# Attention on one core: value matmuls in runs of four steps, five transposed-probability buffers, another order of projections

## The edit

Value matmuls are done in runs of four steps: at step 0 of a phase the last four of the phase before, and at step 4 (of the phases with eight steps) the first four. Each query head has five `pt` buffers; 24 steps of a head are no multiple of five, so the first four steps of a head wait for one more finished value step (`turned_wait`). In step 4 the score tiles stand ahead of the run, in step 0 behind it. The projections with `n % 4` of 0 and 1 are now the keys, at steps 2 and 3 of the short phases (the second into bank 2, which belongs to the score tiles), those of 2 and 3 the queries, at steps 3 and 7 of the long phases. In the short phases the addition to the accumulator moves from step 2 to step 1, and ScalarE does all exponentials of a step ahead of the copy to `ot`.

```diff
@@ -131,6 +131,11 @@
     bias_tab = [take(S) for h in range(2)]
     wv = take(KV_HEADS * HEAD)
 
+    for h in range(2):
+        pt[h].append(wv[:, h * CH:(h + 1) * CH])
+        pt[h].append(take(CH))
+    PT = 5
+
     top[0] = after_ln
     e1, s1 = take(2, E, HEAD), take(2, 2 * HEAD)
     e2, s2 = take(4, 3 * P), take(3 * P)
@@ -220,7 +225,11 @@
 
         return [T for T in (2 * t - 16, 2 * t - 15) if 0 <= T < FIRST_TILES]
 
-    PROJ_PLAN = {0: {3: 0}, 1: {3: 1, 5: 2, 6: 3}}
+    PROJ_PLAN = {0: {2: 0, 3: 1}, 1: {3: 2, 7: 3}}
+
+    def turned_wait(k, s):
+
+        return 2 if step0[k] + s < 4 else 1
 
     def proj_at(k, s, last):
         n = PROJ_PLAN[k % 2].get(s)
@@ -337,7 +346,7 @@
 
         def load_v(g, b):
 
-            sp.wait_ge(sem("av_done"), 3 + STEPS * (g - 1) + 12 * (b + 1))
+            sp.wait_ge(sem("av_done"), PT + STEPS * (g - 1) + 12 * (b + 1))
             sp.dma_start(v_head[b][:, :, :], v_all[:, 8 * b:8 * b + 8, bass.ds(g * HEAD, HEAD)]).then_inc(sem(f"v_loaded{b}"), 16)
 
         def load_wo(g):
@@ -547,7 +556,7 @@
             act.wait_ge(sem("proj_done"), 8 * gg + n + 1)
             i = n % 4
             cs = slice((i % 2) * CH, (i % 2) * CH + CH)
-            if i < 2:
+            if i >= 2:
                 A(q_hi_lo[b][0][0:HEAD, cs], src[0:HEAD, :], ACT.Copy)
                 A(q_hi_lo[b][1][HEAD:P, cs], src[HEAD:P, :], ACT.Copy).then_inc(sem("proj_hi"), 1)
             else:
@@ -586,22 +595,23 @@
                     E_ = STEPS * gg + step0[k] + s
                     lo = max(0, s - 4 * c) * P
                     act.wait_ge(sem("ptA_done"), E_ + 1)
-                    act.wait_ge(sem("av_done"), E_ + 1)
-                    A(pt[0][(step0[k] + s) % 3][:, lo:CH], bank[4][:, lo:CH], ACT.Copy).then_inc(sem("ptA_copied"), 1)
-                    ready = tiles_before(gg, k, s, first, last)
-                    for ng, nk, i, _ in ready[:1]:
+                    act.wait_ge(sem("av_done"), E_ + turned_wait(k, s))
+                    A(pt[0][(step0[k] + s) % PT][:, lo:CH], bank[4][:, lo:CH], ACT.Copy).then_inc(sem("ptA_copied"), 1)
+                    for ng, nk, i, _ in tiles_before(gg, k, s, first, last):
                         exp_tile(ng, nk, i)
                     if s == 0 and not (first and k == 0):
-                        act.wait_ge(sem("av_done"), 3 + E_)
+                        act.wait_ge(sem("av_done"), PT + E_)
                         out_copy(4 * gg + k - 1)
-                    for ng, nk, i, _ in ready[1:]:
-                        exp_tile(ng, nk, i)
                     n = proj_at(k, s, last)
-                    if n is not None:
+                    if n is not None and c == 1:
                         proj_hi(gg + 1, n, k // 2)
+                    if n is not None and c == 0 and s == 3:
+
+                        proj_hi(gg + 1, n - 1, k // 2)
+                        proj_hi(gg + 1, n, k // 2, bank[2])
 
         heads(act, body)
-        act.wait_ge(sem("av_done"), 3 + STEPS * KV_HEADS)
+        act.wait_ge(sem("av_done"), PT + STEPS * KV_HEADS)
         out_copy(4 * KV_HEADS - 1)
         norm(6)
         tables("gelu_and_others")
@@ -920,12 +930,12 @@
                     E_ = STEPS * gg + step0[k] + s
                     lo = max(0, s - 4 * c) * P
                     dve.wait_ge(sem("ptB_done"), E_ + 1)
-                    dve.wait_ge(sem("av_done"), E_ + 1)
-                    V.tensor_copy(pt[1][(step0[k] + s) % 3][:, lo:CH], bank[5][:, lo:CH]).then_inc(sem("ptB_copied"), 1)
+                    dve.wait_ge(sem("av_done"), E_ + turned_wait(k, s))
+                    V.tensor_copy(pt[1][(step0[k] + s) % PT][:, lo:CH], bank[5][:, lo:CH]).then_inc(sem("ptB_copied"), 1)
                     if c == 1 and s == 0 and not last:
 
-                        proj_lo(gg + 1, 4 * (k // 2), k // 2)
-                    if s == 2 and not (first and k == 0):
+                        proj_lo(gg + 1, 4 * (k // 2) + 1, k // 2, bank[2])
+                    if s == 1 + c and not (first and k == 0):
                         if k == 1:
                             dve.wait_ge(sem("acc_added"), 1 + 4 * gg)
                         add_head(4 * gg + k - 1, (k - 1) % 4)
@@ -938,6 +948,8 @@
                     n = proj_at(k, s, last)
                     if n is not None and c == 1:
                         proj_lo(gg + 1, n, k // 2)
+                    if n is not None and c == 0 and s == 3:
+                        proj_lo(gg + 1, n - 1, k // 2)
 
         heads(dve, body)
         add_head(4 * KV_HEADS - 1, 3)
@@ -1194,7 +1206,7 @@
         def proj(gg, n, b, dst=bank[7]):
 
             i = n % 4
-            MM(dst, wq[:, :] if i < 2 else wk[:, :], ch(H0, 2 * b + i % 2), start=True, stop=True).then_inc(sem("proj_done"), 1)
+            MM(dst, wk[:, :] if i < 2 else wq[:, :], ch(H0, 2 * b + i % 2), start=True, stop=True).then_inc(sem("proj_done"), 1)
 
         def scores(gg, k, i, T):
             c, b, j, h = k % 2, k // 2, i // 2, i % 2
@@ -1209,7 +1221,7 @@
                 last = MM(dst, q, k_lo[b][:, o:o + m], start=False, stop=True)
             last.then_inc(sem("scores_done"), 1)
 
-        pe.sem_inc(sem("av_done"), 3)
+        pe.sem_inc(sem("av_done"), PT)
         pe.sem_inc(sem("wout_done"), 1)
         pe.wait_ge(sem("wqk_loaded"), 48)
         for t in range(NT):
@@ -1252,7 +1264,7 @@
             lo = max(0, s - 4 * c) * P
             for h in range(2):
                 pe.wait_ge(sem("ptB_copied" if h else "ptA_copied"), 1 + E_ + 1)
-                t = MM(bank[6][h * HEAD:(h + 1) * HEAD, lo:CH], v_head[b][:, s, :], pt[h][(step0[k] + s) % 3][:, lo:CH], start=(s == 0), stop=(s == steps[k] - 1))
+                t = MM(bank[6][h * HEAD:(h + 1) * HEAD, lo:CH], v_head[b][:, s, :], pt[h][(step0[k] + s) % PT][:, lo:CH], start=(s == 0), stop=(s == steps[k] - 1))
             t.then_inc(sem("av_done"), 1)
 
         def project_out(m, projected):
@@ -1262,42 +1274,48 @@
             pe.wait_ge(sem("acc_added"), 1 + m)
             MM(bank[7], wo[:, :], ot[:, :], start=True, stop=True).then_inc(sem("wout_done"), 1)
 
-        def values_pair(gg, k, s):
-
-            E_ = STEPS * gg + step0[k] + s
-            if s:
-                values(E_ - 2, k, s - 2, 4 * gg + k, 16 * gg + 16)
-                values(E_ - 1, k, s - 1, 4 * gg + k, 16 * gg + 16)
-            else:
-                values(E_ - 2, (k - 1) % 4, steps[k - 1] - 2, 4 * gg + k - 1, 0)
-                values(E_ - 1, (k - 1) % 4, steps[k - 1] - 1, 4 * gg + k - 1, 0)
+        def values_run(gg, k, s):
+
+            for d in range(4):
+                E_ = STEPS * gg + step0[k] + s - 4 + d
+                if s:
+                    values(E_, k, d, 4 * gg + k, 16 * gg + 16)
+                else:
+                    values(E_, (k - 1) % 4, steps[k - 1] - 4 + d, 4 * gg + k - 1, 16 * gg + 16)
 
         def body(gg, first, last):
             for k in range(4):
                 for s in range(steps[k]):
                     turn(gg, k, s)
-                    if s % 2 == 0 and not (first and k == 0 and s == 0):
-                        values_pair(gg, k, s)
+                    if s == 0 and not (first and k == 0):
+                        values_run(gg, k, s)
                     tiles = tiles_at(gg, k, s, last)
-                    if k % 2 and s == 0 and tiles:
-                        pe.wait_ge(sem("proj_lo"), 8 * gg + (8 if k == 1 else 12))
                     for ng, nk, i, T in tiles:
+                        if k % 2 and s == 0:
+
+                            pe.wait_ge(sem("proj_lo"), 8 * gg + (8 if k == 1 else 12) + (2 if i == 1 and not last else 0))
                         scores(ng, nk, i, T)
+                    if s == 4:
+                        values_run(gg, k, s)
                     if s == 1 and not (first and k == 0):
                         if k == 1:
                             pe.wait_ge(sem("wo_loaded"), 16 * gg + 16)
-                        project_out(4 * gg + k - 1, 8 * gg + 8 + (0 if last else (0, 1, 4, 5)[k]))
+                        project_out(4 * gg + k - 1, 8 * gg + 8 + (0 if last else (0, 2, 4, 6)[k]))
                     n = proj_at(k, s, last)
                     if n is not None:
                         if n == 0:
                             pe.wait_ge(sem("wqk_loaded"), 48 * gg + 96)
-                        pe.wait_ge(sem("proj_lo"), 8 * gg + 8 + n)
-                        pe.wait_ge(sem("acc_added"), 1 + 4 * gg + k)
-                        proj(gg + 1, n, k // 2)
+                        if n % 4 == 1:
+                            pe.wait_ge(sem("biased_ready"), TILES * gg + 8 * (k + 1) + 8)
+                            proj(gg + 1, n, k // 2, bank[2])
+                        else:
+                            pe.wait_ge(sem("proj_lo"), 8 * gg + 8 + n)
+                            pe.wait_ge(sem("acc_added"), 1 + 4 * gg + k)
+                            proj(gg + 1, n, k // 2)
 
         heads(pe, body)
```

(4 more changed lines are left out.)

## The program it belongs to

```python
qkv = inputs @ W_qkv
q = ...  # (B, 32, S, 64);  k, v: 16 heads, each repeated for two query heads
scores = jnp.einsum('bhqd,bhkd->bhqk', q, k) / math.sqrt(HEAD_DIM)
scores = scores + slope[h] * (key_position - query_position)
scores = jnp.where(causal, scores, -inf)
attn = softmax(scores, axis=-1)
out = jnp.einsum('bhqk,bhkd->bhqd', attn, v)
return out.transpose(0, 2, 1, 3).reshape(B, S, Q_DIM) @ W_out
```

## Baseline

| what | value |
|---|---|
| median of 3 executions | 1651.39 us (1646.06 to 1653.51) |
| profiled execution, its own time and its span | 1650.87 us, 1649.1 us |
| TensorE matmuls busy | 1555.6 us (94%) |
| VectorE, ScalarE, GpSimd busy | 1098.1, 988.0, 433.7 us (67, 60, 26%) |
| from 700 to 800 us: TensorE, VectorE, ScalarE busy; granted clock | 98.33, 71.84, 67.92 us; 1.00 |
| TensorE matmul waits from 500 to 1200 us: transposes for VectorE's copy (L924) | 6.5 us, 22 times, at most 0.3 us |
| the same: score tiles for VectorE's row maximum (L888) | 5.4 us, 22 times, at most 0.2 us |

### Its profile

The page is one execution under the profiler, slowest core; times in us unless marked ns, Lnnn a source line. Parts: engine busy times, 40 slices in busy tenths (PEclk is TensorE's granted clock), DMA queues, the critical chain, the costliest instruction groups (busy, mean ns, idle before and its releaser), DMA issues.

```text
span 1649.1 us, 26185 instructions
## 1 busy us (share of the span) xinstructions
PE 1555.6 (94%) x7190; PEld 888.2 (54%) x7190; DVE 1098.1 (67%) x2464; ACT 988.0 (60%) x2063; POOL 433.7 (26%) x641
## 2 busy tenths in 40 slices
PE   8799889999999999999999999999999889999994
PEld 4234335666666666666666666666666454444442
DVE  5825766777777767777777777777677464755555
ACT  4254556676666666766676666666666445644443
POOL 2000003434334434343343344334433300000000
PEclk9798899999999999999999999999999989999997
DMA  3000000000000000000000000000000200000000
GB/s 100 0 0 1 0 0 17 8 16 16 6 11 16 8 11 6 17 11 6 11 17 6 11 8 16 11 6 11 17 6 8 50 1 1 0 1 0 1 0 25
DMA packets 56073, 18.99 MB, mean 12 GB/s; under 512 B 43896, under 2 KB 55520, under 8 KB 56032
## 3 DMA queue, kind: packets, MB, share of 16 engines
q1 hardware_dynamic: 53392, 17.07, 4.0%
q10 hardware_dynamic: 2640, 1.41, 0.3%
HBM read 9.04 MB, written 1.05 MB: 6 GB/s over the span
## 4 chain that ended last, share of the span: by engine, by line
PE 79%; DVE 11%; ACT 5%; issue 4%; DVEq 0%; DMA 0%; SPq 0%; ACTq 0%
PE bank L1255 16%; PE bank L1242 12%; PE scores_ps L1208 10%; PE scores_ps L1209 8%; PE bank L1197 6%; PE scores_ps L1355 5%; PE bank L1331 3%; PE bank L1355 3%; PE bank L1221 2%; PE bank L1263 2%; ACT AR L560 2%; PE scores_ps L1049 1%; DVE AR L888 1%; PE scores_ps L1157 1%; PE scores_ps L1129 1%
## 5 line engine op out<-in xcount | busy, mean ns | idle before, releaser
L428 POOL TENSOR_SCALAR AR<-AR,rowinv 128x640 f32<-128x640 f32 (+7 forms) x512 | 375.5, 745 | 652.1 <-DVE rowinv L895 651.6
L888 DVE CUSTOM_DVE_ANT_0 AR<-scores_ps,AR 128x640 f32<-128x640 f32 (+7 forms) x512 | 370.5, 755 | 143.2 <-PE scores_ps L1209 136.8
L560 ACT ACTIVATE AR<-AR,negmax 128x640 f32<-128x640 f32 (+7 forms) x512 | 392.1, 769 | 10.1 <-DVE negmax L888 9.2
L1242 PEld LDWEIGHTS bank<-consts,AR 128*128 128x128 f32 x2304 | 264.4, 141 | 153.8 <-issue 96.1
L1242 PE MATMUL bank<-consts,AR 128*128 128x128 f32 x2304 | 326.8, 276 | 12.3 <-DVE AR L924 9.6
L590 ACT ACTIVATE AR<-bank 128x512 f32<-128x512 f32 (+3 forms) x384 | 187.1, 487 | 235.1 <-PE bank L1242 233.7
L1255 PE MATMUL bank<-AR,v_head 128*64 128x512 f32 (+3 forms) x1536 | 290.2, 499 | 0.0
L924 DVE COPY AR<-bank 128x512 f32<-128x512 f32 (+3 forms) x384 | 211.6, 551 | 103.3 <-PE bank L1242 102.3
L1208 PE MATMUL scores_ps<-k_hi,qA 128*128 128x512 f32 (+3 forms) x384 | 154.6, 403 | 7.8 <-DVE negmax L888 7.7
L1255 PEld LDWEIGHTS bank<-AR,v_head 128*64 128x64 f32 x1536 | 93.3, 136 | 114.2 <-issue 95.1
L1208 PE MATMUL scores_ps<-k_hi,qB 128*128 128x512 f32 (+3 forms) x384 | 140.4, 366 | 0.0
(11 more groups left out here) (271 smaller groups left out, 1949.7 us busy)
## 6 DMA issues: line engine op xcount, KB each, us to landing
v_head<-AR SPq DMA_DIRECT2D x32, 256.0 KB, 2.9
AR<-in_L_attn_hidden_states SPq DMA_DIRECT2D x4, 256.0 KB, 4.6
wq<-in_L_attn_W_qkv SPq DMA_DIRECT2D x16, 64.0 KB, 1.8
wk<-in_L_attn_W_qkv SPq DMA_DIRECT2D x32, 32.0 KB, 1.8
wo<-in_L_attn_W_out SPq DMA_DIRECT2D x16, 64.0 KB, 1.7
out<-AR SPq DMA_DIRECT2D x4, 256.0 KB, 2.9
AR<-in_L_wmod SPq DMA_DIRECT2D x2, 384.0 KB, 5.4
AR<-in_L_ffn_expert_w SPq DMA_DIRECT2D x1, 768.0 KB
```

The costliest lines, as they stand in the source:

```text
L428: g.tensor_scalar(probs[c][j][h], probs[c][j][h], rowinv[:, 8 * c + i:8 * c + i + 1], 1.0, ALU.mult, ALU.mult).then_inc(sem("probs_ready"), 1)
L560: A(probs[c][j][h], biased[i % 2][:, 0:width[c][j]], ACT.Exp, scale=-1.0, bias=negmax[:, 8 * c + i:8 * c + i + 1], accum_out=rowsum[:, 8 * ...
L888: V.tensor_tensor_reduce(out=biased[i % 2][:, 0:n], in0=sp_[:, 0:n], in1=bias_tab[h][:, S - n:S], scale=-HEAD ** -0.5, scalar=3e38, op0=AL ...
L1242: t = nc.tensor.transpose(bank[4 + h][:, j * P:(j + 1) * P], probs[c][j][h][:, s * P:(s + 1) * P], ident)
```

## On the chip

Run time went up by 1.3%.

The changed kernel takes 1672.26 us (median of 4 executions, 1671.14 to 1673.39), the kernel before beside it 1651.52 us: ratio 1.0126, 95% interval 1.0108 to 1.0144. It is slower by about 21 us. The profiled execution has a span of 1670.9 us.

The account below looks back on a forecast made before the run. The prediction took TensorE as the bound, 98% busy at a granted clock of 1.00. From 1651 us it took off 39 and added 14 for new waits, giving 1626; it predicted 1627 us, range 1611 to 1645.

Parts of the forecast that it names:

- what a visit costs: Value matmuls: about 0.33 us for getting in and out; three visits less save 1.0 us per 32.8 us, 32 us in all.
- the term for new waits, 14 us: Waits the change adds: 8 us at the accumulator addition and 6 us at the first step of a head.
- the addition to the accumulator: VectorE's 0.68 us between output projection and next projection, covered by only four transposes: about 0.25 us per element, 8 us.
- the output copy: First step of a head: two tall exponentials precede this 0.59 us copy; 0.4 us net, 16 times, 6 us.
- 7 us for the end of a wait: Keys first shorten VectorE's work ahead of the first score tiles, ending a 0.24 us wait: 7 us saved.
- The strongest way to slower: Late output copy and accumulator wait cost 1.3 us per element instead of 0.45, probabilities late: about 1664 us; slower: 0.07.

## Looking back

### Why the prediction was wrong

The prediction was 1627 us (1611 to 1645) and faster; the kernel takes 1672 us, 21 us more than before.

**Main cause.** TensorE now waits for other engines 5.9 us per key-value head where it waited 2.1 us, and doing the value matmuls in runs of four steps instead of two saves only 2.3 us per head. In the 14 heads between the first and the last that makes 1.48 us each; the last head, without projections between its steps, loses 4.6 us. Half the visits to the value matmuls were also the filler between dependent steps: between a score tile and the tile that needs its buffer back from VectorE, and between transposes and the copy that empties their bank. With VectorE's and ScalarE's work on score tiles halved and TensorE's work untouched, the changed kernel gained 3.71 us per head and the kernel before 1.40, and the changed one became the faster (63.27 against 64.10 us per head, 1620.2 against 1625.6 us in all). So 2.3 us per head of the loss is this tile work standing uncovered, which alone exceeds the net loss of 1.48 us per head.

**Right: what a visit costs.** The prediction took 0.33 us for getting in and out of the value matmuls, so 2.0 us saved per head. Half of that is plain in the trace: a run of 2048 columns takes 3.59 us, 0.17 more than its columns at 2.4 GHz, and a pair of steps lost as much at its exit. The sum fits as well. Added waits of 3.8 us less the longer period of 1.48 give 2.3 us saved; the two kernels with halved tile work give 0.83 + 1.4 = 2.2. The Trainium skill says in TensorEngine Tiling (Array Packing), Key Properties, that changing the tiling mode drains TensorE. The trace agrees in that time is lost where the mode changes: the value matmuls use 64 columns of the array for each query head and everything around them 128, and 0.17 us are lost at the exit of a run whatever its length.

**Wrong: the term for new waits, 14 us.** It priced two places only, the addition to the accumulator and the output copy. Together with the 7 us taken off for a wait that was to end, the prediction put waits at 7 us more than before; they came to 3.8 us more per head, about 57 us for 15 heads. What was missed:
- The long phases, 2.5 us per head. Score tiles have two PSUM buffers, so a tile waits until VectorE is done with the one two places earlier. Before, value pairs in steps 2 and 6 and projections in steps 5 and 6 lay between tall tiles. With both moved away, TensorE waits 0.5 us in step 3, 0.6 in step 6 and 0.6 in step 7 of each long phase. When the projections went back to steps 5 and 6, that wait in step 6 vanished, though the second projection then waited 0.4 us for VectorE's work on the first. The long run can't be used in exchange: VectorE finishes step 4's two tiles in it and then idles for 1.6 us, and ScalarE is idle for 3.0 us of it. Taking step 4's exponentials there won 0.5 us per head, 8 us in all, no more.
- The short phases, 1.3 us per head. The wait for the addition to the accumulator was forecast at 0.25 us per batch element and is 0.6 to 0.9 us together with VectorE's copy before it, of which the copy alone had already cost 0.5 to 0.6 us before; 0.6 us stayed even with halved tile work. The output copy behind two exponentials costs 0.6 us once per head, and the forecast had 0.4.

**Wrong: 7 us for the end of a wait.** The prediction let the wait in step 1 of the long phase end, 0.24 us each time and 7 us in all. It did end, and was twice that size: the eight transposes of step 1 pass in 0.82 us where they took 1.30. But a wait of the same 0.5 us came up in step 3, where no pair in step 2 covers VectorE's addition and two tiles any longer. The wait moved two steps on, and nothing was won.

**The strongest way to slower was right in part.** It named the output copy, the accumulator and late probabilities, and gave 1664 us, near the measured 1672. The first two are there, with a third of the added waits; the larger part, the tall score tiles, it didn't name, so that its time came near is partly luck.

**The parts can't be added.** The runs alone made the kernel slower by 45 us (1695.0 us), the new projections and orders with the old pairs by 42 us (1691.8 us), and both together by 21 us. Without the early keys the short phase has no work between transposes (2.75 us for six of them, 0.64 us of work), and in every second head the granted clock falls to half behind them, about 11 of the 45 us; without the runs the output copy comes too late (2.09 us from the six transposes to the output projection, unhindered 0.65). Which of the two moves is at fault can't be said: each needs the other, and even together they leave less cover than the pairs gave.

**Left open.** How much of the step 3 wait is the addition to the accumulator and how much the two tiles behind it wasn't separated. The first four steps of a head wait for one more finished value step than the others; what part that has in the 0.6 us ahead of the output projection wasn't measured. No kernel was made that keeps the long run in step 4 and pairs elsewhere.

### What to carry to other kernels

When an engine is 98% busy and in lockstep with others, each piece of its work has two values: its cost, and the wait that it covers where it stands. Before merging pieces to save entry costs, write down for each gap that they leave what the next instruction waits for and how long that takes; here 0.33 us saved per visit stood against 0.5 to 2.1 us uncovered. A long stretch of work covers only what the other engines' program order lets them do in it.

### What the runs showed of the hardware

In the kernel before with nothing but the runs added, TensorE's granted clock fell to half in every second head, though no single idle stretch was longer than 0.6 us. The table of stretches of that kernel (us, busy time of each engine, then granted clock, DMA share, GB/s), in the first short phase of one head and then of the next:

```profile
core 0: us, PE busy (x) PEld busy (x) DVE busy (x) ACT busy (x) POOL busy (x), PEclk, DMA share, GB/s
818.30:822.20 3.90, 2.61 (x13) 1.21 (x12) 3.02 (x8) 2.84 (x7) 2.28 (x3) 1.00 0.34 84
822.20:825.60 3.40, 3.39 (x10) 2.02 (x10) 0.07 (x1) 1.49 (x3) 0.91 (x1) 0.54 0.00 0
...
887.40:891.30 3.90, 2.60 (x14) 1.21 (x11) 3.04 (x8) 2.81 (x7) 2.31 (x3) 1.00 0.33 84
891.30:894.70 3.40, 3.40 (x18) 1.82 (x20) 1.42 (x3) 1.78 (x3) 0.89 (x1) 1.00 0.00 0
```

Both stretches have the same waits and the same DMA load, and TensorE is busy for two thirds of each. After the first the granted clock was 0.54, near the 1.2 GHz level, and the projection took 1.63 us instead of 0.93 and the eight transposes 1.84 instead of 0.97; after the second it stayed at 1.00, the 2.4 GHz level. That makes the 69.1 and 67.4 us per head in turn, 1.6 us for each fall, 7 times in the attention, so about 11 of the 45 us that this kernel is slower than the one before. The changed kernel, which fills that phase with projections, kept 1.00 through all heads but the last, which has none to fill it with. There TensorE was busy 2.65 of 4.20 us, and the granted clock was 0.57 in the 4 us behind: a run of 1280 columns took 4.00 us instead of 2.30.

The Trainium skill's page TensorE: Matmul & The Clock Gate, "A second HAM failure mode: psum-queue depth-cycling", tells of a clock that changes level when TensorE idles briefly and often. The trace agrees in kind. Why the clock fell behind one such stretch and not behind its like one head later, no run here shows.
